# Three weight chunks leave the attention steps of an adaLN layer: VectorE takes four of their pieces, and the first projection runs in passes by operand

## The chip, the cores and the metric

The kernel runs on the 8 cores of one Trainium2 chip. Each core computes 2 of the 16 batches and shares nothing with the others. The metric is the device time of the slowest core in microseconds (us); less is better.

## The reference, cut to what matters

One layer with modulated norms: attention with 16 heads, then a feed-forward with a top-2 choice among 8 low-rank experts.

```python
mod = (silu(c) @ wmod).reshape(16, 6, 1, 256)        # sa, ca, ga, sb, cb, gb; ga and gb kept away from 0
h = layernorm(x) * (1 + ca) + sa                     # x: 16 x 256 x 256
q, k, v = split(h @ w_qkv)                           # 16 heads of 128
probs = softmax(q @ k.T / sqrt(128))
values = einsum('bhqk,bhkd->bhkd', probs, v)         # a sum over queries only: v scaled by column sums
x = x + ga * (values @ w_o)
h = layernorm(x) * (1 + cb) + sb
rw, sel = top_k(softmax(h @ Wg.T), 2)                # rw is normalised over the two
for k in range(2):
    e = sel[:, k]
    x1 = h @ W1.T + (mask_e * (h @ A1)) @ B1         # 896 wide, rank 32 for each expert
    x3 = h @ W3.T + (mask_e * (h @ A3)) @ B3
    x2 = silu(x1) * x3
    out += (x2 @ W2.T + (mask_e * (x2 @ A2)) @ B2) * rw[k]
x = x + gb * out
```

## The kernel before

**Split operands.** Each matmul operand is split into a high half (a ScalarE copy to fp32r, `..._hi`) and a low half (the source less the high half, `..._lo`, a subtraction with both inputs in SBUF), and each product is three matmuls: hi by hi, hi by lo and lo by hi (`three_pass`, lines L135 to L137). Weights come from memory in chunks of 128 x 1024 (`raw_chunk`) and are split in pieces of 128 x 512, two for each chunk. For each piece ScalarE makes the high half (`split_hi`, L831) and GpSimd the low half (`split_lo`, L1389). There are 16 head chunks (qk and vo pieces) and 12 feed-forward chunks (left and right pieces): chunk 0 has the low-rank inputs, chunks 1 to 7 the seven tiles of the up projection, chunks 8 to 11 the down projection.

**Order.** Every engine runs a list that is written out by hand; semaphores that only count up tie the lists together. `PIECES` is the one order in which ScalarE makes high halves; a wait for a piece is a wait for its place in that order. SyncE issues the loads in the order of `CHUNKS`, each into one of three slots (early ones into six), and waits there for the low half of what the slot held before.

**Attention.** 24 steps: 8 heads with both batches (steps 0 to 7), then heads 8 to 15 with batch 0 (steps 8 to 15) and with batch 1 (steps 16 to 23). In a step TensorE does the scores, the projection of a head to come, the column sums and values of the step before (`column_sums`, `project_values`) and the output of the one before that (`project_out`, which waits for `values_lo`). From step 19 on GpSimd runs in each step: `split_values_lo(i - 2)`, `split_wsum_lo(i)`, then at most one piece of a late chunk. In steps 16 to 23 the layer norm, the router and the low-rank inputs of batch 0 are worked in between. `LATE_CHUNKS` is the order l0 to l7 of the chunks 8, 4, 5, 9, 6, 7, 10, 11; they lie where the ring of head weights was.

**Feed-forward.** Seven tiles f for each batch b. TensorE does `up_first(b, f)`, `up_lora(b, f - 1, 1)` and `down(b, f - 2)`; ScalarE the silu and high halves (`split_v_hi`); VectorE `glu_of` and low halves (`split_v_lo`); GpSimd multiplies by the routing weights (`weigh`, L1421) and adds (`add_choices`, L1426). During batch 0 the norm and routing of batch 1 run in between: `statistics2`, `inverse_deviation2` (GpSimd, L1407), `normalise2`, `routing`, `spread_choices` (L1173), `weights` (L1180). TensorE turns the results in `turn_normalised` (L575), `turn_masks` (L595) and `turn_weights` (L603). For tile f = 4 VectorE's order is `split_v_lo(0, 2, 1)`, `split_v_lo(0, 2, 2)`, `glu_of(0, 4, 0)`, `weights(1)`.

**Start.** TensorE multiplies ones by ones (`warm_up`), turns four token blocks, does the first modulation, warms up again and then runs `project_first`.

Of the kernel before, what the change touches and what calls it, by code (L numbers as in the profile page):

```python
# [6 lines left out]
F32 = mybir.dt.float32  # L7
F32R = mybir.dt.float32r
BF16 = mybir.dt.bfloat16
ALU = mybir.AluOpType  # L10
# [7 lines left out]
NB = B // CORES  # L18
# [48 lines left out]
assert len(LATE_CHUNKS) == LATE  # L67
CHUNKS_OF_STEP = [[] for _ in range(NSTEPS)]
for step, chunks in {0: "h2", 1: "h3 h4", 2: "h5 h6", 3: "h7 f0", 4: "h8 h9", 5: "h10 f1", 6: "h11 h12", 7: "h13", 8: "h14", 9: "h15",
                     11: "f2", 13: "f3", 16: "l0", 18: "l1", 20: "l2", 22: "l3"}.items():  # L70
    for c in chunks.split():
        kind, n = c[0], int(c[1:])
        CHUNKS_OF_STEP[step].append(LATE_CHUNKS[n] if kind == "l" else ({"h": "head", "f": "ffn"}[kind], n))
AFTER_STEPS = [LATE_CHUNKS[n] for n in range(4, LATE)]
AFTER_IN_TILE = {2: AFTER_STEPS[0:1], 3: [], 4: AFTER_STEPS[1:2], 5: AFTER_STEPS[2:3], 6: AFTER_STEPS[3:]}


def last_use_of_place(n):
# [24 lines left out]
PIECES = pieces_of(CHUNKS[:1]) + pieces_of(CHUNKS[1:2])  # L103
PIECES += [p for step in PIECES_OF_STEP for p in step] + ffn_pieces(AFTER_STEPS)
AT = {p: n for n, p in enumerate(PIECES)}

# [31 lines left out]
class Memory:  # L140
# [11 lines left out]
    def sem(self, name):  # L152
        return self.ctx.enter_context(self.nc.semaphore(name))
# [21 lines left out]
def layer_kernel(nc, x_tok, x_chan, c_chan, mod_first, mod_rest, heads, ffn, router_w, out):  # L175
    with ExitStack() as ctx:
# [119 lines left out]
        mod_first_loaded, mod_rest_loaded = sem("mod_first_loaded"), sem("mod_rest_loaded")  # L296
        first_qk_loaded = sem("first_qk_loaded")
        raw_loaded = [sem(f"raw_loaded{r}") for r in range(RAW + BORROWED)]
        w_hi_ready, w_lo_ready = sem("w_hi_ready"), sem("w_lo_ready")
        silu_ready_c, mod_ready = sem("silu_c_ready"), sem("mod_ready")  # L300
        mod_copied, mod_rest_copied = sem("mod_copied"), sem("mod_rest_copied")
        gate_step, gates_ready = sem("gate_step"), sem("gates_ready")
# [87 lines left out]

        def chunk_is_there(eng, c, half="ffn right"):

            eng.wait_ge(w_lo_ready, AT[half, c] + 1)

        block = ctx.enter_context(nc.Block())

# [1 line left out]
        @block.sync  # L398
        def _(sp):
            def load_chunk(n):  # L400


                if BEFORE[n] is not None:
                    kind, c = CHUNKS[BEFORE[n]]
                    sp.wait_ge(w_lo_ready, AT["vo" if kind == "head" else "ffn right", c] + 1)
                elif SLOT[n] >= RAW:
                    sp.wait_ge(*((xnT_ready, NB * QT), (h_lo_ready, KT), (mod_ready, 1))[SLOT[n] - RAW])
                kind, c = CHUNKS[n]
                if n == 0:
                    sp.dma_start(raw[0][:, 0:QK], heads[0, :, 0:QK]).then_inc(first_qk_loaded, 16)  # L410
                    sp.dma_start(raw[0][:, QK:CHUNK], heads[0, :, QK:CHUNK]).then_inc(raw_loaded[0], 16)
                    return
                sp.dma_start(raw[SLOT[n]][:], (heads if kind == "head" else ffn)[c]).then_inc(raw_loaded[SLOT[n]], 16)

            for t in range(2):
                rows = slice(t * QT, (t + 1) * QT)
                sp.dma_start(x_sb[:, rows, :], x_tok[:, rows, :]).then_inc(x_loaded[t], 16)
            sp.dma_start(w_first[:], mod_first).then_inc(mod_first_loaded, 16)
            load_chunk(0)
            load_chunk(1)  # L420
            sp.dma_start(w_rest[:], mod_rest).then_inc(mod_rest_loaded, 16)
            load_chunk(2)
            sp.dma_start(x2T[:], x_chan).then_inc(xT_loaded, 16)
            sp.dma_start(wgT[:], router_w).then_inc(wg_loaded, 16)
            for n in range(RAW, len(CHUNKS)):
                load_chunk(n)
            for b in range(NB):
                for k in range(KT):

                    sp.wait_ge(y_ready, KT * b + k + 1)  # L430
                    sp.dma_start(out[:, k, b * S:(b + 1) * S], y_out[:, k, :]).then_inc(stored, 16)
            sp.wait_ge(stored, 16 * KT * NB)
# [3 lines left out]
        def _(pe):  # L436
# [24 lines left out]
            def turn_tokens():  # L461
                pe.wait_ge(ident_ready, 1)
                for t in range(NB * QT):
                    pe.wait_ge(xn_ready, t + 1)
                    for k in range(KT):
                        last = nc.tensor.transpose(ps_s[k][:, t * P:(t + 1) * P], x_sb[:, t, k * P:(k + 1) * P], ident[:])
                    last.then_inc(xnT_ready, 1)
                    if t % QT:
                        warm_up(2)


            def project_first():

                w = [slice(n * DH, (n + 1) * DH) for n in range(2 * KT)]
                pe.wait_ge(w_lo_ready, AT["qk", 0] + 1)
                for k in (1, 0):
                    pe.wait_ge(h_hi_ready[k], 1)
                    for b in range(NB):
                        for t in range(2):
                            for part in (qk_hi, qk_lo):  # L480
                                nc.tensor.matmul(pair_bank(0, b)[:, t], part[:, 0, w[t * KT + k]], h_hi[:, k, b * S:(b + 1) * S],
                                                 start=(k == 1 and t == 0 and part is qk_hi), stop=False, skip_group_check=True)
                for b in range(NB):
                    for k in range(KT):
                        pe.wait_ge(h_lo_ready, k + 1)
                        for t in range(2):
                            last = nc.tensor.matmul(pair_bank(0, b)[:, t], qk_hi[:, 0, w[t * KT + k]], h_lo[:, k, b * S:(b + 1) * S],
                                                    start=False, stop=(k == KT - 1), skip_group_check=True)
                    last.then_inc(proj_ready, 1)

            def project(i, those=None):
                h, _, _ = STEPS[i]

                pe.wait_ge(w_lo_ready, AT["qk", h] + 1)
                for j in those or batches(i):
                    cols = slice(j * S, (j + 1) * S)
                    for t in range(2):
                        for k in range(KT):
                            w = slice((t * KT + k) * DH, (t * KT + k + 1) * DH)
                            last = three_pass(nc, pair_bank(i, j)[:, t], qk_hi[:, h % QK_RING, w], qk_lo[:, h % QK_RING, w],  # L500
                                              h_hi[:, k, cols], h_lo[:, k, cols], k == 0, k == KT - 1)
                    last.then_inc(proj_ready, 1)
# [26 lines left out]
            def project_values(i):  # L529

                at_least(pe, values_lo_ready if i <= FULL else values_ready, i)
                h, _, _ = STEPS[i]

                pe.wait_ge(w_lo_ready, AT["vo", h] + 1)
                cols = columns(i)
                for k in range(KT):
                    w = slice(V_AT - QK + k * DH, V_AT - QK + (k + 1) * DH)
                    last = three_pass(nc, ps_v[:, cols], vo_hi[:, h % VO_RING, w], vo_lo[:, h % VO_RING, w],
                                      h_hi[:, k, cols], h_lo[:, k, cols], k == 0, k == KT - 1)
                last.then_inc(v_ready, 1)  # L540
# [269 lines left out]
        def _(act):  # L810
# [176 lines left out]
            nc.scalar.activation(table_probe[:], tanh_gap[:], ACT.Silu).then_inc(probe_ready, 1)  # L987
            copy_weights(0)
            split_a_hi(0, [2, 3])
            for b in range(NB):  # L990
                q, before, after = b + 1, b > 0, b + 1 < NB
                if before:
# [35 lines left out]
        def _(dve):  # L1028
# [169 lines left out]
            def split_first_a_lo(q, w):  # L1198
# [2 lines left out]
                dve.wait_ge(a_hi_ready, 4 * q + n + 1)  # L1201
                nc.vector.tensor_tensor(a_lo[q][w][0][:], a_masked[n % 2][:], a_hi[q][w][0][:].bitcast(F32), ALU.subtract).then_inc(a_lo_ready[0], 1)

            def glu_of(b, f, k):
                dve.wait_ge(silu_ready[k], FT * b + f + 1)
                dve.wait_ge(up_ready[k], 2 * FT * b + 2 * f + 2)
                at_least(dve, weighted[k], FT * b + f)
                nc.vector.tensor_tensor(glu[k][:], ps_x3[(f + b) % 2][:, 0:S], silu[k][:], ALU.mult).then_inc(glu_ready[k], 1)  # L1208
# [127 lines left out]
            for b in range(NB):  # L1336
# [17 lines left out]
                for f in range(2, FT):  # L1354
# [10 lines left out]
                        weights(q)  # L1365
                    glu_of(b, f - 1, 1)
                    split_v_lo(b, f - 1, 0)
                    if after and f == 3:
                        routing(q, range(3, 12))
                        spread_choices(q)  # L1370
                    if after and f == 4:
                        step_of_masks(q)
                split_v_lo(b, FT - 2, 1)
# [11 lines left out]
        def _(pool):  # L1385
# [76 lines left out]
            split_second_a_lo(0, 0)  # L1462
            split_second_a_lo(0, 1)
            weigh(0, 0, 0)
            for b in range(NB):
                q, after = b + 1, b + 1 < NB
                if b > 0:
                    weigh(b, 0, 0)
                for f in range(1, FT):
# [6 lines left out]
                        split_h2_lo(q)  # L1476
                    if after and f >= 5:
                        split_second_a_lo(q, f - 5)
                    if b == 0 and f >= 2:
                        for piece in ffn_pieces(AFTER_IN_TILE[f])[:-1 if f == FT - 1 else None]:  # L1480
                            split_lo(piece)
                if after:
# [61 lines left out]
```

## Time and profile before

| what | us |
|---|---|
| time, median of 3 runs (lowest, highest) | 256.97 (256.39, 257.18) |
| the profiled execution: time | 256.13 |
| the profiled execution: span of the slowest core (all cores 253.5 to 254.3) | 254.3 |
| TensorE busy in that span | 244.2 (96%) |
| VectorE, ScalarE, GpSimd busy | 172.2, 148.8, 140.7 |

The profile is of one execution, on its slowest core. The span runs from the first to the last instruction; 1.8 us of the profiled execution's time lie around it. The granted clock of TensorE is 1.000 on all cores. A matmul's row begins where the matmul was issued and its end is modelled, so rows of matmuls that follow each other overlap: matmuls of 256 columns are issued 0.118 us apart, and a row shows 0.28.

### The profile page before, as it was taken

The numbers are of one execution on the slowest core, as the hardware profiler recorded it, in microseconds if no ns is written. First come the engines' busy times: TensorE is split into PE (matmuls) and PEld (weight loads), VectorE is DVE, ScalarE is ACT, GpSimd is POOL, SyncE is SP. The second block draws the span as 40 slices with busy tenths as digits, with TensorE's granted clock in tenths as the row PEclk, the third lists the DMA queues.
The fourth block names the chain that finished last, engine by engine and source line by source line (L and its number), as shares of the span: only waits on it lengthen the run. The fifth ranks groups of instructions, "written<-read, shape, count | busy, mean of one in ns | idle before, by whom it ended". The sixth has DMA issues, their size and how long they took to land. (4 is left out here: it accounts for less than half of the span.)

```text
span 254.3 us, 5382 instructions; the slowest of 8 cores (253.5 to 254.3 us)
## 1 busy us (share of the span) xinstructions
PE 244.2 (96%) x1954; PEld 237.4 (93%) x1954; DVE 172.2 (68%) x391; ACT 148.8 (59%) x395; POOL 140.7 (55%) x152
## 2 busy tenths in 40 slices
PE   7999999999999999999798989999999999999994
PEld 7999999999999999999797879999999899999993
DVE  3366787777977778879967865677746675333374
ACT  2276898888887667867595485544455332222231
POOL 2345589888885625625576446673747833333320
PEclk9999999999999999999999999999999999999999
DMA  6998234264550000220220120001000001000001
GB/s 151 295 306 320 89 95 155 86 175 157 140 189 4 0 1 3 82 85 1 85 82 15 70 84 3 1 9 76 0 3 0 3 0 41 4 0 3 3 0 44
DMA packets 5787, 18.19 MB, mean 72 GB/s; under 512 B 896, under 2 KB 1408, under 8 KB 5632
## 3 DMA queue, kind: packets, MB, share of 16 engines
q1 hardware_dynamic: 5616, 17.84, 22.7%
q8 instruction: 16, 0.26, 0.4%
q14 instruction: 11, 0.09, 0.1%
q10 hardware_dynamic: 144, 0.00, 0.0%
HBM read 17.31 MB, written 0.52 MB: 70 GB/s over the span
## 5 line engine op out<-in xcount | busy, mean ns | idle before, releaser
L1398 POOL TENSOR_TENSOR wsum_lo<-wsum,wsum_hi 128x256 fp32r<-128x256 f32 (+1 forms) x24 | 22.2, 927 | 35.6 <-ACT wsum_hi L871 35.6
L1081 DVE TENSOR_REDUCE negmax<-ps_s 128x2 f32<-128x512 f32 x32 | 21.9, 688 | 16.8 <-PE ps_s L137 16.8
L1421 POOL TENSOR_TENSOR first_weighted<-glu,weightT 128x256 f32<-128x256 f32 x14 | 10.3, 737 | 31.3 <-DVE glu L1208 31.3
L1389 POOL TENSOR_TENSOR qk_lo<-raw_chunk,qk_hi 128x512 fp32r<-128x512 f32 x16 | 20.7, 1296 | 9.9 <-ACT qk_hi L831 9.9
L871 ACT CAST wsum_hi<-wsum 128x256 fp32r<-128x256 f32 (+1 forms) x24 | 11.5, 478 | 24.7 <-DVE wsum L1096 24.7
L1389 POOL TENSOR_TENSOR vo_lo<-raw_chunk,vo_hi 128x512 fp32r<-128x512 f32 x16 | 20.8, 1298 | 6.2 <-ACT vo_hi L831 6.2
L854 ACT ACTIVATE probs<-ps_s,negmax 128x256 f32<-128x256 f32 x48 | 22.6, 474 | 2.7 <-DVE negmax L1081 2.7
L1389 POOL TENSOR_TENSOR late_lo<-raw_chunk,late_hi 128x512 fp32r<-128x512 f32 x16 | 21.7, 1365 | 0.0
L135 PE MATMUL ps_o<-values_hi,vo_hi 128*128 128x256 f32 x64 | 18.7, 292 | 3.1 <-POOL values_lo L1402 3.0
L135 PE MATMUL ps_s<-pair_hi 128*128 128x256 f32 x64 | 18.4, 287 | 0.0
L137 PE MATMUL ps_s<-pair_hi,pair_lo 128*128 128x256 f32 x64 | 18.1, 282 | 0.0
L136 PE MATMUL ps_s<-pair_lo,pair_hi 128*128 128x256 f32 x64 | 18.1, 282 | 0.0
L915 ACT CAST v_hi<-second_weighted 128x256 fp32r<-128x256 f32 x14 | 5.7, 406 | 20.9 <-POOL second_weighted L1421 19.6
L136 PE MATMUL ps_o<-values_lo,vo_hi 128*128 128x256 f32 x64 | 17.8, 279 | 0.0
L137 PE MATMUL ps_o<-values_hi,vo_lo 128*128 128x256 f32 x64 | 17.8, 278 | 0.0
L137 PE MATMUL ps_k<-h_hi,qk_lo 128*128 128x256 f32 x60 | 16.8, 280 | 0.0
L137 PE MATMUL ps_q<-h_hi,qk_lo 128*128 128x256 f32 x60 | 16.8, 280 | 0.0
L136 PE MATMUL ps_k<-h_lo,qk_hi 128*128 128x256 f32 x60 | 16.8, 280 | 0.0
L136 PE MATMUL ps_q<-h_lo,qk_hi 128*128 128x256 f32 x60 | 16.8, 280 | 0.0
L135 PE MATMUL ps_k<-h_hi,qk_hi 128*128 128x256 f32 x60 | 16.8, 279 | 0.0
L135 PE MATMUL ps_q<-h_hi,qk_hi 128*128 128x256 f32 x60 | 16.8, 279 | 0.0
L1213 DVE TENSOR_TENSOR v_lo<-second_weighted,v_hi 128x256 fp32r<-128x256 f32 x14 | 8.6, 617 | 12.0 <-ACT v_hi L915 12.0
(290 smaller groups left out, 1022.7 us busy)
## 6 DMA issues: line engine op xcount, KB each, us to landing
raw_chunk<-heads SPq DMA_DIRECT2D x15, 512.0 KB, 5.7
raw_chunk<-ffn SPq DMA_DIRECT2D x12, 512.0 KB, 4.0
mod_rest_sb<-mod_rest SPq DMA_DIRECT2D x1, 1024.0 KB, 11.4
x_sb<-x_tok SPq DMA_DIRECT2D x2, 256.0 KB, 3.7
mod_first_sb<-mod_first SPq DMA_DIRECT2D x1, 512.0 KB, 6.5
raw_chunk<-heads SPq DMA_DIRECT2D x2, 256.0 KB, 7.9
x2T<-x_chan SPq DMA_DIRECT2D x1, 512.0 KB, 14.1
yT<-y_out SPq DMA_DIRECT2D x4, 128.0 KB, 1.9
```

The costliest lines, as they stand in the source:

```text
L135: nc.tensor.matmul(out, w_hi, x_hi, start=first, stop=False, **kw)
L136: nc.tensor.matmul(out, w_hi, x_lo, start=False, stop=False, **kw)
L137: return nc.tensor.matmul(out, w_lo, x_hi, start=False, stop=last, **kw)
L854: nc.scalar.activation(target, ps_s[j][:, t * S:(t + 1) * S], ACT.Exp, bias=negmax[:, n:n + 1], accum_out=rowsum[:, n:n + 1]).then_inc(pro ...
L871: nc.scalar.copy(wsum_hi[:, columns(i)], flat[:, columns(i)]).then_inc(wsum_hi_ready, 1)
L915: nc.scalar.copy(v_hi[k][(f + b) % 2][:], src[:]).then_inc(v_hi_ready[k], 1)
L1081: nc.vector.tensor_reduce(negmax[:, j * QT:(j + 1) * QT], ps_s[j][:].rearrange("p (q s) -> p q s", q=QT), AX.X, ALU.max, negate=True).then ...
L1213: nc.vector.tensor_tensor(v_lo[k][(f + b) % 2][:], src[:], v_hi[k][(f + b) % 2][:].bitcast(F32), ALU.subtract).then_inc(v_lo_ready[k], 1)
L1389: nc.gpsimd.tensor_tensor(lo, source, hi.bitcast(F32), ALU.subtract).then_inc(w_lo_ready, 1)
L1398: nc.gpsimd.tensor_tensor(wsum_lo[:, columns(i)], flat[:, columns(i)], wsum_hi[:, columns(i)].bitcast(F32), ALU.subtract).then_inc(wsum_lo ...
L1421: nc.gpsimd.tensor_tensor(target[:], glu[k][:], weightT[b][:, k, :], ALU.mult).then_inc(weighted[k], 1)
```

## The change

Three chunks (l1, l2 and l3: chunks 4, 5 and 9) no longer have pieces in steps 18 to 23; only l0 is left there, in steps 16 and 17. Chunk 4 is split by ScalarE and GpSimd ahead of the feed-forward loop, on GpSimd behind `weigh(0, 0, 0)`. The high halves of chunks 5 and 9 come behind tile 2's work on ScalarE, and VectorE makes their four low halves: two in tile 2 and two in tile 3, behind `spread_choices(1)`. Chunk 6 moves to tile 3; 7, 10 and 11 keep tiles 4, 5 and 6. In tile 3 of batch 0 GpSimd waits for the end of `spread_choices(1)` ahead of its pieces. `project_first` takes the high weight half with all of h_hi first and waits for the low half only behind that. The pair of warm-up matmuls behind the fourth token block goes.

```diff
-                     11: "f2", 13: "f3", 16: "l0", 18: "l1", 20: "l2", 22: "l3"}.items():
+                     11: "f2", 13: "f3", 16: "l0"}.items():
...
-AFTER_STEPS = [LATE_CHUNKS[n] for n in range(4, LATE)]
-AFTER_IN_TILE = {2: AFTER_STEPS[0:1], 3: [], 4: AFTER_STEPS[1:2], 5: AFTER_STEPS[2:3], 6: AFTER_STEPS[3:]}
+AFTER_STEPS = [LATE_CHUNKS[n] for n in range(1, LATE)]
+AFTER_IN_TILE = {2: AFTER_STEPS[1:3], 3: AFTER_STEPS[3:4], 4: AFTER_STEPS[4:5], 5: AFTER_STEPS[5:6], 6: AFTER_STEPS[6:]}
+VECTOR_CHUNKS = AFTER_IN_TILE[2]
...
+VECTOR_PIECES = ffn_pieces(VECTOR_CHUNKS)
+POOL_AT = {p: n for n, p in enumerate(p for p in PIECES if p not in VECTOR_PIECES)}
...
         def chunk_is_there(eng, c, half="ffn right"):
-            eng.wait_ge(w_lo_ready, AT[half, c] + 1)
+            if (half, c) in VECTOR_PIECES:
+                eng.wait_ge(vector_lo_ready, VECTOR_PIECES.index((half, c)) + 1)
+            else:
+                eng.wait_ge(w_lo_ready, POOL_AT[half, c] + 1)
...
-                    if t % QT:
+                    if t == 1:
                         warm_up(2)
...
-                pe.wait_ge(w_lo_ready, AT["qk", 0] + 1)
-                for k in (1, 0):
-                    pe.wait_ge(h_hi_ready[k], 1)
-                    for b in range(NB):
-                        for t in range(2):
-                            for part in (qk_hi, qk_lo):
+                pe.wait_ge(w_hi_ready, AT["qk", 0] + 1)
+                for part in (qk_hi, qk_lo):
+                    if part is qk_lo:
+                        pe.wait_ge(w_lo_ready, POOL_AT["qk", 0] + 1)
+                    for k in (1, 0):
+                        if part is qk_hi:
+                            pe.wait_ge(h_hi_ready[k], 1)
+                        for b in range(NB):
+                            for t in range(2):
...
             split_a_hi(0, [2, 3])
+            for piece in ffn_pieces(AFTER_STEPS[:1]):
+                split_hi(piece)
...
+            def split_weights_lo(piece):
+                source, hi, lo = split_places(piece)
+                dve.wait_ge(w_hi_ready, AT[piece] + 1)
+                nc.vector.tensor_tensor(lo, source, hi.bitcast(F32), ALU.subtract).then_inc(vector_lo_ready, 1)
...
                     split_v_lo(b, f - 1, 0)
+                    if after and f == 2:
+                        for piece in VECTOR_PIECES[:2]:
+                            split_weights_lo(piece)
                     if after and f == 3:
                         routing(q, range(3, 12))
                         spread_choices(q)
+                        for piece in VECTOR_PIECES[2:]:
+                            split_weights_lo(piece)
...
             weigh(0, 0, 0)
+            for piece in ffn_pieces(AFTER_STEPS[:1]):
+                split_lo(piece)
...
-                    if b == 0 and f >= 2:
+                    if b == 0 and f == 3:
+                        pool.wait_ge(route, ROUTE + 14)
+                    if b == 0 and f >= 3:
                         for piece in ffn_pieces(AFTER_IN_TILE[f])[:-1 if f == FT - 1 else None]:
                             split_lo(piece)
```

## Rows read from the trace of the kernel before

**Rows 1.** The page, part 1: busy time and share of each engine.

```profile
PE 244.2 (96%) x1954; PEld 237.4 (93%) x1954; DVE 172.2 (68%) x391; ACT 148.8 (59%) x395; POOL 140.7 (55%) x152
```

**Rows 2.** Stretches: length, busy time of each engine (instructions), granted clock, DMA.

```profile
120.00:151.00 31.00, 27.22 (x223) 25.72 (x222) 24.28 (x63) 20.04 (x58) 18.01 (x20) 1.00 0.19 54
151.00:199.00 48.00, 47.83 (x403) 47.14 (x400) 31.48 (x69) 24.66 (x58) 30.18 (x31) 1.00 0.06 22
```

**Rows 3.** Waits of TensorE, the whole span: us in total, times, longest.

```profile
PE ps_o L135 <- POOL values_lo L1402: 3.0, 3, 1.4
```

**Rows 4.** Timeline of TensorE around its waits in steps 19 to 23.

```profile
124.22 0.28 PE L137 MATMUL ps_v<-h_hi,vo_lo 128*128 128x256 f32 x1
125.90 0.36 PE L135 MATMUL ps_o<-values_hi,vo_hi 128*128 128x256 f32 x1 [1.40 <-POOL values_lo L1402]
...
138.42 0.36 PE L135 MATMUL ps_o<-values_hi,vo_hi 128*128 128x256 f32 x1 [0.80 <-POOL values_lo L1402]
...
139.57 0.39 PE L135 MATMUL ps_q<-h_hi,early_hi 128*128 128x256 f32 x1 [0.20 <-POOL h_lo L1393]
...
149.85 0.35 PE L135 MATMUL ps_o<-values_hi,vo_hi 128*128 128x256 f32 x1 [0.81 <-POOL values_lo L1402]
```

**Rows 5.** Timeline of GpSimd, steps 18 and 19.

```profile
123.14 0.69 POOL L1407 TENSOR_TENSOR ln_rstd<-ln_vareps,minus_half 128x2 f32<-128x2 f32 x1
123.79 1.28 POOL L1389 TENSOR_TENSOR late_lo<-raw_chunk,late_hi 128x512 fp32r<-128x512 f32 x1
125.02 0.73 POOL L1402 TENSOR_TENSOR values_lo<-values,values_hi 128x256 fp32r<-128x256 f32 x1
```

**Rows 6.** Groups by shape: count, busy us, mean ns (GpSimd, ScalarE, VectorE).

```profile
L1389 POOL TENSOR_TENSOR late_lo<-raw_chunk,late_hi 128x512 fp32r<-128x512 f32 x8 | 10.3, 1290 | 0.0
L831 ACT CAST late_hi<-raw_chunk 128x512 fp32r<-128x512 f32 x8 | 5.0, 619 | 0.0
L1202 DVE TENSOR_TENSOR a_lo<-a_masked,a_hi 128x512 fp32r<-128x512 f32 x4 | 2.7, 687 | 4.4 <-ACT a_hi L903 4.4
```

**Rows 7.** Timeline of VectorE, routing of batch 0 in step 22.

```profile
138.34 1.21 DVE L1160 TENSOR_TENSOR ranked<-equal,first_rank 128x16 f32<-128x16 f32 x1
```

**Rows 8.** The start: timeline of TensorE, then issues with KB and us to landing.

```profile
9.31 0.61 PE L441 MATMUL ps_q<-ones 128*128 128x128 f32 x4
9.75 1.95 PE L457 MATMUL ps_v<-silu_c,mod_first_sb 128*128 128x128 f32 x16
...
mod_first_sb<-mod_first SPq DMA_DIRECT2D x1, 512.0 KB, 6.5
```

**Rows 9.** Feed-forward tiles 0 to 2 of batch 0: GpSimd, VectorE, TensorE.

```profile
156.71 0.73 POOL L1421 TENSOR_TENSOR first_weighted<-glu,weightT 128x256 f32<-128x256 f32 x1
...
160.25 0.70 POOL L1407 TENSOR_TENSOR ln_rstd<-ln_vareps,minus_half 128x2 f32<-128x2 f32 x1 [0.57 <-DVE ln_vareps L1129]
...
160.98 0.99 DVE L1134 TENSOR_SCALAR xn<-ps_s,ln_meanvar,ln_rstd 128x256 f32<-128x256 f32 x2 [0.81 <-POOL ln_rstd L1407]
...
163.08 0.60 PE L575 MATMUL ps_s<-ident,xn 128*128 128x128 f32 x4
```

**Rows 10.** Tiles 3 and 4: VectorE, then TensorE's turn of the weights.

```profile
174.56 0.76 DVE L1173 CAST chosen_by_rank<-onehot 128x512 bf16<-128x512 f32 x2
...
176.40 0.23 DVE L1180 TENSOR_SCALAR weight<-tanh_gap 128x2 f32<-128x2 f32 x2
...
177.75 0.60 PE L603 MATMUL ps_s<-ident,weight 128*128 128x128 f32 x4
```

**Rows 11.** GpSimd and VectorE side by side, tiles 2 and 4.

```profile
166.73 2.71 POOL L1389 TENSOR_TENSOR late_lo<-raw_chunk,late_hi 128x512 fp32r<-128x512 f32 x2
166.77 1.53 DVE L1213 TENSOR_TENSOR v_lo<-second_weighted,v_hi 128x256 fp32r<-128x256 f32 x1 [2.68 <-ACT v_hi L915]
...
178.67 0.86 POOL L1421 TENSOR_TENSOR second_weighted<-glu,weightT 128x256 f32<-128x256 f32 x1 [1.36 <-DVE glu L1208]
178.84 0.97 DVE L1184 TENSOR_TENSOR mask_step<-masks 128x512 bf16<-128x512 bf16 x1
```

More of the change, by code:

```diff
@@ L298, in layer_kernel @@
         raw_loaded = [sem(f"raw_loaded{r}") for r in range(RAW + BORROWED)]
-        w_hi_ready, w_lo_ready = sem("w_hi_ready"), sem("w_lo_ready")
+        w_hi_ready, w_lo_ready, vector_lo_ready = sem("w_hi_ready"), sem("w_lo_ready"), sem("w_lo_by_vector_ready")
         silu_ready_c, mod_ready = sem("silu_c_ready"), sem("mod_ready")
@@ L404, in load_chunk @@
                     kind, c = CHUNKS[BEFORE[n]]
-                    sp.wait_ge(w_lo_ready, AT["vo" if kind == "head" else "ffn right", c] + 1)
+                    if kind == "ffn":
+                        chunk_is_there(sp, c)
+                    else:
+                        sp.wait_ge(w_lo_ready, POOL_AT["vo", c] + 1)
                 elif SLOT[n] >= RAW:
@@ L492, in project @@
                 h, _, _ = STEPS[i]
-                pe.wait_ge(w_lo_ready, AT["qk", h] + 1)
+                pe.wait_ge(w_lo_ready, POOL_AT["qk", h] + 1)
                 for j in those or batches(i):
@@ L532, in project_values @@
                 h, _, _ = STEPS[i]
-                pe.wait_ge(w_lo_ready, AT["vo", h] + 1)
+                pe.wait_ge(w_lo_ready, POOL_AT["vo", h] + 1)
                 cols = columns(i)
```

## The prediction, made before the result was known

> **What bounds the kernel now.** I read the busy times first: TensorE is busy 96% of the span, no other engine over 68% [rows 1]. So an edit can gain only where TensorE stands still, and loses only where it makes TensorE stand. The stretches say where that is: between 120 and 151 us TensorE works 27.22 of 31.00 us, between 151 and 199 us 47.83 of 48.00, both at the full granted clock [rows 2]. The waits of TensorE then name the cause of the first hole: 3.0 us in three waits of the output projection for GpSimd's `values_lo` [rows 3]. Last I read the timeline there. Between issues the holes are longer than the waits shown, since a matmul's row ends 0.16 us behind its issue slot of 0.118. The first is 125.90 - 124.22 - 0.12 = 1.56 us, of which 1.40 is shown [rows 4]. There are seven such holes in steps 19 to 23, the first at 125.90 and the last at 149.85 [rows 4]. Their sum is the stretch's idle time and seven times 0.16: 3.78 + 1.12 = 4.9 us [rows 2].
>
> **Edit 1, six pieces leave steps 18 to 23.** Each takes GpSimd 1.29 us and ScalarE 0.62 us [rows 6]. GpSimd's list has the piece of step i ahead of `values_lo(i - 1)` of the next step, and TensorE's output projection waits for that. In step 19 `values_lo` began at 125.02, right behind the piece, which had followed the inverse deviation of 123.14 [rows 5]. Without the piece it begins where the inverse deviation ends, at 123.86, and TensorE goes on 1.16 us earlier; 0.4 of the 1.56 us stays. The second and third such waits (0.96 us each between issues) are of the same kind, and there nothing else stands behind: `wsum_lo` is done when `values_hi` comes, so both holes close. The fourth row, lora's wait for `h_lo` at 139.57 (0.36), stays with about 0.3: `h_lo` too begins 1.3 us earlier, but TensorE asks for it 2.1 us earlier [rows 4]. The three others are of 0.2 to 0.4 us each, for `values_lo`, the routing masks and `wsum_lo`. The last two hang on VectorE too, where a routing product of 16 elements took 1.21 us beside GpSimd [rows 7] and should take some 0.2 alone, as two instructions of 2 elements take 0.23 [rows 10]; with pieces gone about 0.8 of their 1.0 us goes. At the end the masked low-rank inputs and `values_lo(23)` follow TensorE with the same distance, but for some 0.1. Sum: 4.9 less 0.4, 0.3, 0.2 and 0.15 is **3.85 us gained**. The bounds: 1.9 if VectorE's chain (maximum, row weights, values) takes over each time, and the whole 4.9.
>
> **Edit 2, the start.** The two warm-up matmuls stand from 9.31 to 9.75, and the modulation follows at once [rows 8]. Its weights were issued at 1.65 and landed 6.5 us later, before 9.31 [rows 8]. So modulation begins 0.44 us earlier, and all that hangs on it: the copies of sa and ca, h_hi, the first projection. **0.44 us gained**, at worst nothing. The order by operand gains nothing by itself: the low half of the first piece is there a microsecond ahead of the first projection, since that waits for h_hi. The number of matmuls is the same, the accumulation too. The loads of this stretch are early enough that no engine waits for one behind the first chunk.
>
> **Edit 3, chunk 4 ahead of the loop.** GpSimd's two pieces (2 x 1.29 = 2.6 us) stand behind the `weigh` that ends at 157.44. They push the next weighs and the inverse deviation of batch 1 from 160.25 to about 161.6 [rows 9], as 1.3 of the 2.6 us fill gaps of GpSimd. The normalisation follows its inverse deviation directly (0.81 us idle ahead of it, put down to it) and ends at 163.3 in place of 161.97. TensorE's turn stood at 163.08 [rows 9], so it has 1.1 us of slack and needs 1.4: **0.3 us lost**. Low halves of tile 0 come 1.5 us later, but TensorE asks for them only 2 us behind their old end. ScalarE's two copies (1.2 us) push the first silu, whose product came 1.1 us ahead of its use; the place where TensorE next waits does not move. The load of a slot's next chunk starts behind these pieces and has several us.
>
> **Edit 4, VectorE's four pieces and GpSimd's wait.** The nearest row for a piece on VectorE is `a_lo`, the same shape and operation: 0.69 us, 0.61 from start to start [rows 6]. The two in tile 2 fall into idle time of VectorE (2.68 us ahead of the row at 166.77 [rows 11]), so they cost nothing; without that cover each would be 0.6 us on the chain of tile 3, which waits for TensorE with some 0.6 to spare. ScalarE's four high halves there (2.5 us) delay the high halves of tile 1, with over 2 us to spare. The two in tile 3 stand right behind `spread_choices(1)`, which ended at 175.32 and was followed by two low halves, one glu and `weights(1)` until 176.63; TensorE's turn of the weights stood at 177.75 [rows 10]. That is 1.1 us of slack. Two undisturbed pieces use 1.2: a loss of 0.1 to 0.2, the lower bound.
>
> They are not undisturbed: GpSimd's new wait releases its two pieces of chunk 6 at that very moment. Where both engines subtract from SBUF, VectorE stands until GpSimd's instruction ends: a `v_lo`, half a piece in size, took 1.53 us beside a late piece [rows 11], where the whole of `a_lo` takes 0.69. The engines also take turns: `mask_step` comes right behind a `v_lo` in VectorE's list, yet GpSimd's product of 178.67 got in between, and `mask_step` took 0.97 us, to 0.28 behind GpSimd's end at 179.53 [rows 11]. So I count: end of spreading 175.62 (with the 0.3 lost before), VectorE's piece 0.61, GpSimd's 1.29, VectorE's second 0.55, GpSimd's second 1.29, the first `v_lo` 0.28, and the second, glu and weights 0.9: 180.5. TensorE is ready at 178.05 and starts about 0.15 behind the weights. I take **2.4 us lost** there, as alternating is what the rows show (upper bound 2.6, lower 0.2). Beyond this point the lists stand to each other as before: chunk 7 keeps its tile, and VectorE has its old lead over TensorE again, because TensorE has waited. The Trainium skill, "SBUF — State Buffer", section "Who interferes with whom", says that issue order decides who blocks and that the loser stands for the whole instruction; by that the sum is this one, and if VectorE kept the pair for both its pieces it would be 1.3 us less.
>
> Moved instructions that issue nothing else: the loads of chunks 9, 6, 7, 10 and 11 wait for low halves of the chunks before them in their slots, now partly by VectorE. Each chunk is split again a tile or more behind the release of its slot, a tile being some 7 us of TensorE, and SyncE's list holds nothing else until the outputs.
>
> **Sum.** -3.85 - 0.44 + 0.3 + 2.4 = -1.6 us. The profiled execution took 256.13 us (span 254.3 and 1.8 around it); the median of the runs is 256.97, 0.84 above it. The forecast is 256.97 - 1.6 = **255.4 us**. No change can be told from one of under 0.3%, 0.77 us.
>
> **Rivals.**
> - *VectorE goes first.* It keeps ahead of GpSimd for both pieces, or GpSimd's wake-up comes late; then the weights are 0.1 to 0.2 us late, not 2.4. For it: at spreading's end VectorE's next instruction is already queued, GpSimd must first see a semaphore. Against it: the row of `mask_step` [rows 11]. Time: 256.97 - 4.29 + 0.5 = 253.2.
> - *The attention's gain does not come.* The holes are taken over by VectorE's chain: from 120 to 151 us it is busy 24.28 of 31.00 us [rows 2], and only the half of the holes closes, 1.9 us. Against it: two of the three long waits end with GpSimd directly behind a piece. Time: 256.97 - 1.9 - 0.44 + 2.7 = 257.3, no change.
> - *The clock falls, slower than before.* TensorE's new wait of 2.4 us at 178 is longer than any in the trace, of which the longest (1.56 us) left the granted clock at 1.00 [rows 2, 4]. If it drops to 1.2 GHz, the other level, every microsecond of work costs another until it rises. It decides from 1.6 + 0.8 = 2.4 us of work at the lower level on; with 3.5 us: 258.9. The Trainium skill, "TensorE: Matmul & The Clock Gate", section "HAM oscillation — how this bites in real kernels", tells of a kernel whose waits between groups of matmuls let the clock fall; here the trace shows no fall.
> - *The edits do nothing.* Not possible as a whole: the pieces do leave the queue ahead of `values_lo`.
>
> **How the numbers follow.** Forecast as summed (both losses and most of the gain) 0.48, its own range 254.6 to 256.4; VectorE first, or a stall half as long, 0.30 (252.7 to 254.5); the gain does not come 0.14 (256.4 to 257.8); slower by the clock or a delay in VectorE's routing chain of the same size 0.08. The range leaves out the clock and the edges of the others: 252.9 to 257.2. Faster by over 0.3% (below 256.2): 0.30 and nine tenths of 0.48, 0.74. Same: the rest of the forecast and most of the third case, 0.15. Slower: 0.11.
>
> **What the changed kernel's profile would show.** Edit 1: no wait over 0.5 us for `values_lo` between 120 and 151, TensorE over 97% busy there. Edit 2: modulation at 9.3. Edit 3: a wait of TensorE of 0.2 to 0.5 us for `xn`. Edit 4: VectorE's fourth piece at 1.5 us or more in place of 0.69, and a wait of TensorE for the weights of 2 to 2.6 us (VectorE first: none). I am wrong if the weights are on time, or if values on VectorE replace the waits for `values_lo`.

## The result and the profile after

The changed kernel took 255.94 us (median of 18 runs), the kernel before 256.78 in the same rounds: a ratio of 0.9967, 95% interval 0.9958 to 0.9977. That is 0.84 us less where 1.6 were forecast. The direction and the range held, and of the sum's four terms three hold to within 0.2 us. The start's term did not come, and a cost is missing from the sum that the forecast had only as a rival: TensorE's clock.

The view of all cores first: span in us and mean granted clock, four of the eight. The granted clock is a share of TensorE's full clock, 2.4 GHz.

```profile
core 0: 251.7 us, clock 1.000
core 1: 253.8 us, clock 0.993
...
core 6: 253.2 us, clock 0.993
core 7: 251.9 us, clock 1.000
```

Before, all cores had 1.000 and lay within 0.8 us. Now they fall into two groups, three cores with 0.993 and five with 1.000, and the slowest sets the time. The next rows are of core 1; first the busy times, then the two stretches of [rows 2].

```profile
PE 244.6 (96%) x1950; PEld 237.9 (94%) x1950; DVE 176.6 (70%) x395; ACT 148.4 (58%) x395; POOL 136.7 (54%) x148
```

```profile
120.00:151.00 31.00, 30.46 (x254) 29.38 (x253) 25.31 (x69) 21.34 (x58) 12.14 (x16) 1.00 0.06 18
151.00:199.00 48.00, 45.42 (x367) 44.42 (x365) 34.89 (x67) 23.06 (x57) 32.58 (x33) 0.96 0.13 45
```

TensorE's 3.78 us of idle time between 120 and 151 [rows 2] are now 0.54. In the feed-forward, 0.17 us have become 2.58, and the granted clock of the stretch is 0.96. The waits of TensorE say what stood there, as [rows 3] did for attention:

```profile
PE ps_s L615 <- DVE weight L1194: 2.1, 1, 2.1
...
PE ps_o L138 <- POOL values_lo L1427: 0.3, 1, 0.3
```

The timeline of TensorE, to be held against [rows 4, 9, 10]: the first long wait in attention, the turn of batch 1's normalised tokens, the turn of its weights.

```profile
124.27 0.36 PE L138 MATMUL ps_o<-values_hi,vo_hi 128*128 128x256 f32 x1 [0.26 <-POOL values_lo L1427]
...
158.76 0.33 PE L587 MATMUL ps_s<-ident,xn 128*128 128x128 f32 x1
...
175.71 0.62 PE L615 MATMUL ps_s<-ident,weight 128*128 128x128 f32 x4 [2.06 <-DVE weight L1194]
```

GpSimd in steps 18 and 19, against [rows 5]: the piece is gone, and `values_lo` stands 0.76 us behind the start of the inverse deviation instead of 1.88.

```profile
122.62 0.69 POOL L1432 TENSOR_TENSOR ln_rstd<-ln_vareps,minus_half 128x2 f32<-128x2 f32 x1
123.38 0.74 POOL L1427 TENSOR_TENSOR values_lo<-values,values_hi 128x256 fp32r<-128x256 f32 x1
```

VectorE behind the end of spreading, and GpSimd beside it (for [rows 10, 11]):

```profile
170.29 0.76 DVE L1187 CAST chosen_by_rank<-onehot 128x512 bf16<-128x512 f32 x2
170.97 2.37 DVE L1222 TENSOR_TENSOR late_lo<-raw_chunk,late_hi 128x512 fp32r<-128x512 f32 x2
173.26 1.49 DVE L1233 TENSOR_TENSOR v_lo<-second_weighted,v_hi 128x256 fp32r<-128x256 f32 x1
...
175.34 0.22 DVE L1194 TENSOR_SCALAR weight<-tanh_gap 128x2 f32<-128x2 f32 x2
```

```profile
171.13 3.33 POOL L1414 TENSOR_TENSOR late_lo<-raw_chunk,late_hi 128x512 fp32r<-128x512 f32 x2 [2.16 <-DVE chosen_by_rank L1187]
```

The engines took turns. VectorE's two pieces took 2.37 us where two alone take 1.28 (below), the `v_lo` behind them 1.49, and GpSimd's two 3.33 where the two ahead of the loop took 2.52. The weights were written at 175.56, and TensorE, ready at 173.49 (0.12 us behind the issue of the matmul before), turned them at 175.71, 2.22 us later.

Microsecond by microsecond behind that wait, core 1, the granted clock is the number behind the five engines:

```profile
176.00:177.00 1.00, 1.00 (x11) 1.00 (x9) 1.00 (x2) 0.63 (x2) 1.00 (x2) 0.90 0.94 356
177.00:178.00 1.00, 1.00 (x6) 1.00 (x6) 0.39 (x1) 1.00 (x3) 0.92 (x3) 0.50 0.85 348
...
180.00:181.00 1.00, 1.00 (x9) 1.00 (x9) 0.93 (x1) 0.00 (x0) 0.65 (x1) 0.90 0.00 0
```

The clock fell to 0.50, its 1.2 GHz level, while TensorE was fully busy again, and six or seven matmuls started in a microsecond instead of eleven. It fell after the wait, so the wait is paid for, and then slower work on top. Cores 3 and 6 fell at the same place; the other five had the same wait and did not fall. Between the turn of the weights and the first matmul of the last low-rank product, core 0 needed 71.89 us (175.24 to 247.13), core 1 73.44 (175.71 to 249.15), and the kernel before 71.90 (177.75 to 249.65). The fall costs **1.5 us** on the three profiled cores that have it. Of the 144 core executions of the 18 runs 67 had a mean clock of 0.993, one to six in each run, and the slowest core was one of them in every run. Their median span is 253.6 us, that of the other 77 252.5. These lie 1.1 us apart and not 1.5; why, and why one core falls and its neighbour does not, no run shows.

The table below leaves out runs in which the cores of one die, or of both, ran at a lower clock than the others, as some runs of the kernel before did too: six of e4's seven, four of e10's seven, two of e1's twelve and one of e11's five.

### The profile page after: what moved, and what is told of

Read it like the earlier page. It is cut to its first block, busy times and chain, and to the rows that moved or that the text cites. A ratio compares the mean times of both kernels' runs of the same rounds, so it can differ in the third digit from the quotient of the medians.

```text
span 253.8 us, 5375 instructions; the slowest of 8 cores (251.7 to 253.8 us)
## 1 busy us (share of the span) xinstructions
PE 244.6 (96%) x1950; PEld 237.9 (94%) x1950; DVE 176.6 (70%) x395; ACT 148.4 (58%) x395; POOL 136.7 (54%) x148
## 4 chain that ended last, share of the span: by engine, by line
PE 69%; issue 9%; POOL 9%; DVE 7%; DMA 3%; ACT 1%; SPq 0%; POOLq 0%; DVEq 0%
PE ps_s L138 4%; PE ps_s L140 4%; PE ps_o L138 4%; PE ps_s L139 4%; PE ps_q L138 4%; PE ps_q L140 4%; PE ps_q L139 4%; PE ps_o L140 4%; PE ps_o L139 4%; PE ps_v L138 4%; PE ps_k L138 4%; PE ps_k L140 4%; PE ps_k L139 4%; DMA raw_chunk<-heads 3%; PE ps_v L140 3%
## 5 line engine op out<-in xcount | busy, mean ns | idle before, releaser
L1414 POOL TENSOR_TENSOR late_lo<-raw_chunk,late_hi 128x512 fp32r<-128x512 f32 x12 | 16.8, 1416 | 2.2 <-DVE chosen_by_rank L1187 2.2
L138 PE MATMUL ps_o<-v_hi,late_hi 128*128 128x256 f32 x56 | 16.4, 293 | 0.0
```

Of the source, the lines that this page charges most:

```text
L138: nc.tensor.matmul(out, w_hi, x_hi, start=first, stop=False, **kw)
L1414: nc.gpsimd.tensor_tensor(lo, source, hi.bitcast(F32), ALU.subtract).then_inc(w_lo_ready, 1)
```

## Experiments

All times are medians beside runs of the kernel before on the same chip. "Weights" is the wait of TensorE for `weights(1)`. A core "with a fall" has a mean clock under 0.995.

| kernel | ratio to before (95%) | median us | weights, us | cores with a fall |
|---|---|---|---|---|
| changed | 0.9967 (0.9958 to 0.9977) | 255.94 | 2.06 | 67 of 144 |
| e1 warm-up edit alone | 0.9989 (0.9977 to 1.0001) | 256.53 | none | 1 of 80 |
| e5 both start edits | 0.9993 (0.9968 to 1.0017) | 257.13 | none | 0 of 96 |
| e2 wait filled | 0.9927 (0.9910 to 0.9944) | 255.24 | filled | 0 of 48 |
| e3 GpSimd behind the weights | 0.9851 (0.9833 to 0.9868) | 252.91 | none | 1 of 32 |
| e11 the same again | 0.9842 (0.9824 to 0.9860) | 253.05 | none | 0 of 32 |
| e4 four pieces in tile 2 | one run: 254.19 us | | 0.97 | 0 of 8 |
| e10 three in tile 2 | 0.9907 (0.9880 to 0.9934) | 254.18 | 1.5 | 0 of 24 |
| e6 no wait of GpSimd | 0.9915 (0.9886 to 0.9945) | 254.95 | 0.34, masks 1.29 | 0 of 72 |
| e7 GpSimd makes all | 0.9870 (0.9827 to 0.9912) | 254.07 | masks 1.06 | 0 of 48 |
| e8 = e3, low ranks later | 0.9859 (0.9813 to 0.9904) | 253.3 | none | 1 of 48 |
| e9 = e3, old start | 0.9844 (0.9828 to 0.9860) | 252.96 | none | 0 of 40 |

Among all kernels here but the changed one, 6 of 896 core executions had a fall of that size (three of them in the kernel before).

**e2: does the clock's fall come from the wait, and what does it cost?**

```diff
                 pe.wait_ge(maskT_ready, 2 * q + 2)
+                if q == 1:
+                    for _ in range(9):
+                        nc.tensor.matmul(ps_p[:, 0:P], ones[:], ones[:], start=True, stop=True)
                 pe.wait_ge(route, ROUTE * (q + 1))
```

> The changed kernel with nine more 128-column fp32 matmuls of ones by ones (2.1 us, their result is overwritten) ahead of the turn of batch 1's routing weights, where TensorE stood 2.2 us. Theory (the wait itself costs 2.2 us, and on top of it the granted clock falls to half for some 3.5 us on about half of the cores, which costs those cores 1.1 us): granted clock 1.000 on all 8 cores, all spans near 252.4, time 1 us below the changed kernel, about 254.8 us, ratio to before 0.992. Rival (the clock falls for a reason other than the wait): cores with 0.993 as often as in the changed kernel, and its time.

The nine matmuls do nothing but keep TensorE busy for the 2 us. Core 0 in the same place:

```profile
174.00:175.00 1.00, 1.00 (x12) 1.00 (x11) 1.00 (x3) 0.00 (x0) 0.42 (x1) 1.00 0.54 119
...
177.00:178.00 1.00, 1.00 (x11) 1.00 (x10) 0.34 (x1) 1.00 (x3) 0.92 (x3) 1.00 0.84 246
```

No core fell in 48, and the ratio went from 0.9967 to 0.9927: **1.0 us for the slowest core**, from work that computes nothing. This is less than the 1.5 us of a core: without falls the slowest of eight is itself above the mean core, 253.3 us for 252.6 in e2. The rival is out.

**e3 and e11: GpSimd's pieces away from VectorE's.** GpSimd's wait in tile 3 moves from the end of spreading to the weights.

```diff
-                        pool.wait_ge(route, ROUTE + 14)
+                        pool.wait_ge(route, 2 * ROUTE)
```

> The changed kernel, but in tile 3 GpSimd waits for batch 1's routing weights (VectorE, tile 4) instead of the end of spreading, so its two pieces of chunk 6 no longer stand beside VectorE's third and fourth piece. Theory (the pair of engines takes turns and that makes the wait): VectorE's two pieces 0.6 to 0.7 us each, the wait for the weights 0.1 to 0.2 us instead of 2.2, clock 1.000 on all cores; 2.1 and 1.1 us less than the changed kernel: about 252.7 us, ratio to before 0.984. Rival (the delay only moves: GpSimd's pieces and the weighing behind them are late for tile 5): a new wait of 1 us or more for v_lo or chunk 6 between 178 and 190 us, time 254 or more.

> The kernel in which GpSimd waits for the weights in tile 3, once more, beside the two others on the same chip. Theory: as the first time, ratio to before 0.985, no wait for the weights on any core, clock 1.000.

VectorE, then GpSimd, in e3:

```profile
171.93 1.28 DVE L1222 TENSOR_TENSOR late_lo<-raw_chunk,late_hi 128x512 fp32r<-128x512 f32 x2
173.13 0.42 DVE L1233 TENSOR_TENSOR v_lo<-second_weighted,v_hi 128x256 fp32r<-128x256 f32 x1
...
174.14 0.23 DVE L1194 TENSOR_SCALAR weight<-tanh_gap 128x2 f32<-128x2 f32 x2
```

```profile
174.44 2.72 POOL L1414 TENSOR_TENSOR late_lo<-raw_chunk,late_hi 128x512 fp32r<-128x512 f32 x2 [4.50 <-DVE weight L1194]
```

TensorE's turn of the weights follows the matmul of 174.33 without a wait:

```profile
174.51 0.62 PE L615 MATMUL ps_s<-ident,weight 128*128 128x128 f32 x4
```

The same two pieces take 1.28 us, the `v_lo` 0.42, and the wait for the weights is gone on all eight cores. One constant is worth 3 us: 2 for the wait, 1 for the clock. GpSimd stood idle 4.5 us and was late for nothing: from the turn of the weights on, TensorE needs the same 71.9 us. So the rival (the delay only moves) is out. e11, the same kernel on another occasion, repeats it.

**e4 and e10: fewer pieces behind spreading.** The list of VectorE's pieces is cut at four or at three instead of two; in e4 the loop behind spreading goes.

```diff
-                        for piece in VECTOR_PIECES[:2]:
+                        for piece in VECTOR_PIECES:          # e4; in e10 [:3], and [3:] in tile 3
```

> The changed kernel with all four of VectorE's pieces in tile 2; GpSimd's wait stays. Theory (only the pieces between spreading and the weights cost anything): routing of batch 1 0.5 us later, a wait of 0.2 us for the masks and one of 0.5 for the weights, no fall of the clock; about 253.4 us, ratio 0.987. Rival (VectorE as a whole is full here, so the place of the pieces does not matter): a wait of about 2 us in tile 2 to 4 for routing or low halves, time as the changed kernel.

> The changed kernel with three of VectorE's pieces in tile 2 and one in tile 3, GpSimd's wait as in the changed kernel. Theory (taking turns: each of VectorE's subtractions in tile 3 and 4 waits for one piece of GpSimd): a wait for the weights of 1.5 to 1.8 us, between the 1.0 with none and the 2.1 with two; the clock stays at 1.000 on most cores, as it did at 1.0 and 1.6 us, and falls on few if at all; about 254.0 us, ratio 0.988. Rival (the clock falls at any wait over 1.5 us): cores with 0.993 in every run, time 255.

VectorE in e10 behind spreading:

```profile
173.07 0.68 DVE L1222 TENSOR_TENSOR late_lo<-raw_chunk,late_hi 128x512 fp32r<-128x512 f32 x1
173.67 1.50 DVE L1233 TENSOR_TENSOR v_lo<-second_weighted,v_hi 128x256 fp32r<-128x256 f32 x1
175.09 1.49 DVE L1233 TENSOR_TENSOR v_lo<-both_weighted,v_hi 128x256 fp32r<-128x256 f32 x1
...
176.84 0.22 DVE L1194 TENSOR_SCALAR weight<-tanh_gap 128x2 f32<-128x2 f32 x2
```

The first of VectorE's subtractions goes through at 0.68: it began 0.16 us ahead of GpSimd's first piece (173.23). Each of the next two pays one piece of GpSimd, whichever subtractions they are. So the cost of the place is 0.97, 1.5 and 2.06 us with none, one and two pieces: about half a microsecond for a piece of 0.6, on a base that GpSimd's two pieces alone set. For e4 the expectation had this base at half its size (0.5 us for the weights, 0.2 for the masks; it was 0.97 and under 0.1). At 1.0 and 1.5 us the clock stays, on 8 and 24 cores. e4 has one run, and e10 three, with late loads in one of them (TensorE waited 1.7 us for the first modulation's weights on the slowest core); their times say less than their waits.

**e6: GpSimd's wait removed.**

```diff
-                    if b == 0 and f == 3:
-                        pool.wait_ge(route, ROUTE + 14)
```

> The changed kernel without GpSimd's wait for the end of spreading in tile 3. Theory (each subtraction or product of routing stands until GpSimd's piece ends): routing's last part takes 1.5 to 2.5 us more, a wait of about 1 us for the masks and 0.5 to 1 us for the weights, each shorter than the 2.2 us of the changed kernel, so the clock stays at 1.000; about 255 us or a little less, ratio 0.991. Rival (the pieces are through before routing needs VectorE): no wait over 0.3 us, time near 253.

```profile
169.90 1.21 DVE L1180 SCALAR_TENSOR_TENSOR logits_rest<-onehot,logits 128x16 f32<-128x16 f32 x1
...
171.35 1.02 DVE L1170 TENSOR_TENSOR equal<-logits_rest,top 128x16 f32<-128x16 f32 x1
```

Two routing instructions of 16 elements (0.17 alone) last until a piece of GpSimd ends, as in [rows 7]. TensorE's waits are 1.29 us for the masks and 0.34 for the weights:

```profile
173.84 0.62 PE L607 MATMUL ps_s<-ident_bf,chosen_by_rank 128*128 128x128 bf16 x8 [1.29 <-DVE chosen_by_rank L1187]
...
176.28 0.62 PE L615 MATMUL ps_s<-ident,weight 128*128 128x128 f32 x4 [0.34 <-DVE weight L1194]
```

Their sum is 0.4 us less than 2.06, but the time is 1.3 us better than the changed kernel's (0.9915 against 0.9967), because after two shorter waits the clock stayed, on all 72 cores. The wait that the change added to protect routing made the kernel slower than no wait at all.

**e7: GpSimd makes VectorE's four pieces, on top of e3.**

```diff
-VECTOR_CHUNKS = AFTER_IN_TILE[2]
+VECTOR_CHUNKS = []
...
-                    if b == 0 and f >= 3:
+                    if b == 0 and f >= 2:
                         for piece in ffn_pieces(AFTER_IN_TILE[f])[:-1 if f == FT - 1 else None]:
```

> The kernel in which GpSimd waits for the weights in tile 3, but with the four pieces of chunks 5 and 9 made by GpSimd in tile 2 instead of by VectorE. Theory (beside a piece of GpSimd each low half and routing product of VectorE stands, so giving pieces to VectorE pays): low halves of tile 1 take 1.3 to 1.5 us each, routing ends a microsecond later, a wait of 0.7 to 1 us for the masks; 0.8 us above the kernel with VectorE's pieces, about 253.7 us, ratio 0.988. Rival (where the pieces are made is free as long as they leave attention): the same time as that kernel, 0.985.

```profile
165.07 1.34 DVE L1233 TENSOR_TENSOR v_lo<-second_weighted,v_hi 128x256 fp32r<-128x256 f32 x1 [2.85 <-ACT v_hi L927]
166.33 1.50 DVE L1233 TENSOR_TENSOR v_lo<-both_weighted,v_hi 128x256 fp32r<-128x256 f32 x1
...
169.28 1.25 DVE L1233 TENSOR_TENSOR v_lo<-first_weighted,v_hi 128x256 fp32r<-128x256 f32 x1
```

Three low halves pay for GpSimd's 5.4 us of pieces, and the masks come 1.06 us late. From the turn of batch 1's residual to that of its weights, TensorE needs 21.2 us on every core, 20.1 in e3. So VectorE's part in the change is worth 1.1 us, if GpSimd keeps away from it afterwards. The mean span of all cores agrees (2.8 us under the kernel before, e3's 3.9); the ratios of the slowest core, 0.9870 and 0.9851, differ by 0.5 us only, with intervals that overlap.

**e1, e5 and e9: the start.** e1 is the kernel before with one line changed, e5 adds the passes by operand as in the change's diff, and e9 is e3 with both undone.

```diff
-                    if t % QT:
+                    if t == 1:
                         warm_up(2)
```

> The kernel before with one edit: the pair of warm-up matmuls behind the fourth token block is gone. Theory (the start is a chain through the first modulation, worth 0.44 us): TensorE's first modulation at 9.3 instead of 9.75 us, first projection near 12.7, and 0.4 to 0.5 us less at the end, ratio 0.998. Rival (the start's gain is made up later by the loads, or needs the order by operand): no change at the end, with the first score matmuls of step 0 or a later step where they were.

> The kernel before with both edits of the start: without the pair of warm-up matmuls, and with the first projection in passes by operand. Theory (the order by operand gives nothing where the first chunk lands early, and hides the wait for its low half, 0.8 us on one core of the run with the warm-up edit alone, where it lands late): no core waits for the low half of the first piece; first projection within 3.4 us of the modulation on nearly every core; ratio to before 0.998, some 0.1 us under the kernel with the one edit. Rival (the order is worth nothing anywhere): ratio as with the one edit, 0.999, and cores whose first projection begins early stand in the middle of it.

> The kernel in which GpSimd waits for the weights in tile 3, with both edits of the start undone (the pair of warm-up matmuls is back, the first projection interleaves high and low weights). Theory (on the slowest core the start is set by the landing of the first loads, so its edits are worth 0.1 to 0.3 us in the median): 0.2 us above the same kernel with the edits, about 253.2 us, ratio 0.986. Rival (the 0.44 us of the single core's trace is there for the slowest core too): 0.4 us or more above.

With e9 at 0.9844 and its twins with the edits at 0.9851 and 0.9842, the edits are worth nothing that these runs can tell; e1 has 0.1%, an interval that reaches zero. The mean core says the same: its span is 250.46 us in e9 and 250.41 in e11. The expectations had more: 0.998 for e1 and e5, 0.986 for e9. The cores show why. The first modulation began between 8.75 and 9.75 us on the eight cores of the kernel before, and between 8.49 and 9.85 in e1, on the mean core 0.3 us earlier. But the first projection, which needs the first chunk too, began at 12.87 on the mean core of both, and on e1's last core at 13.73, against 13.15. On e1's slowest core, ScalarE and TensorE:

```profile
11.72 0.62 ACT L831 CAST qk_hi<-raw_chunk 128x512 fp32r<-128x512 f32 x1 [7.49 <-DMA raw_chunk<-heads]
12.24 0.16 ACT L933 COPY modT<-ps_v 128x4 f32<-128x4 f32 x1
...
13.73 0.39 PE L481 MATMUL ps_q<-h_hi,qk_hi 128*128 128x256 f32 x1 [0.83 <-POOL qk_lo L1389]
```

The first chunk's high half stands ahead of the copies of sa and ca in ScalarE's list, and here its load came 1.7 us later than in the trace before (`qk_hi` at 10.00). Whether the order by operand helps such a core stays open: no core of e5 had a late chunk. In e6, which has that order, the first projection began 1.93 us behind the start of a late `qk_hi` (core 6), here 2.01, a difference of 0.1 us.

**e8: the same idea at 199 us.** On top of e3, GpSimd waits for `v_lo` of the sum before its low halves of the low-rank inputs.

```diff
                     if after and f >= 5:
+                        pool.wait_ge(v_lo_ready[2], FT * b + f)
                         split_second_a_lo(q, f - 5)
```

> The kernel in which GpSimd waits for the weights in tile 3, and in tiles 5 and 6 GpSimd's low halves of the low-rank inputs also wait for VectorE's last low half of the tile before (v_lo of the sum), which TensorE waited for at 199 us in every kernel so far (0.6 us). Theory (this wait is of the same kind: the low half stands until GpSimd's subtraction ends): that low half takes 0.42 instead of 1.25 us, the hole of 0.62 us closes; about 252.3 us, ratio 0.983. Rival (GpSimd's last pieces are then late for TensorE): a wait of 0.5 us or more for late_lo or a_lo behind 199 us, same time or more.

A miss. That low half takes 0.43 us as hoped, and its wait of TensorE is gone. But the pieces behind it now stand beside the next tile's low half:

```profile
199.94 1.47 POOL L1414 TENSOR_TENSOR late_lo<-raw_chunk,late_hi 128x512 fp32r<-128x512 f32 x1
```

```profile
200.46 1.24 DVE L1233 TENSOR_TENSOR v_lo<-both_weighted,v_hi 128x256 fp32r<-128x256 f32 x1 [0.19 <-ACT v_hi L927]
```

```profile
201.75 0.39 PE L138 MATMUL ps_v<-v_hi,late_hi 128*128 128x256 f32 x1 [0.45 <-DVE v_lo L1233]
```

TensorE waits 0.5 us there and twice 0.2 elsewhere; from the weights on core 0 needs 72.3 us, 71.9 in e3. The wait moved, and 0.4 us came on top.

The best version is e3 (or e11, e9), 1.5% under the kernel before and 1.2% under the changed one.

## Why the prediction was right where it was, and where it was not

The terms are read between the same places of the two profiled executions, core 2 before and core 1 after; "the turn" of something is the start of its first matmul.

- *Attention, -3.85.* From the value projection at 84 us to the turn of batch 1's residual, TensorE needed 73.65 us before (84.29 to 157.94) and 69.67 after (83.79 to 153.46), and within 0.1 us of that on every core: **-3.98**. The residues were as counted, 0.42 us at 124.27 for 0.4. Right, and the rival that VectorE's chain takes over is out.
- *The start, -0.44.* Mis-sized: 0 to 0.3 us on the slowest core. The steps that failed are "landed before 9.31" and "early enough that no engine waits for one behind the first chunk": one core's loads said nothing of the slowest of eight. On e1's slowest core the first chunk was late, on e5's the modulation's weights (1.1 us). Even the core whose rows were read, core 2, began its first projection at 13.18 in the changed kernel and at 13.15 before.
- *Chunk 4, +0.3.* From the turn of the residual to that of the normalised tokens 5.30 us for 5.14: +0.16. The mechanism held at half the size; the wait for `xn` of 0.2 to 0.5 us that was to be seen was 0.15 between issues.
- *VectorE's four pieces and GpSimd's wait, +2.4.* From there to the turn of the weights 16.95 us for 14.67: **+2.28**. The alternating is what e3, e4 and e10 show part by part. Its count is not the 2.4 that went into the sum, though: weights at 180.5 and a start 0.15 behind them, against ready at 178.05, are 2.6 us, which the prediction calls its upper bound, and no reason is given for the 0.2 taken off. From the end of spreading (171.05) to the end of the weights (175.56) the run took 4.51 us where 4.9 were counted. So 2.4 lies within 0.1 us of the measured term in part by luck. "VectorE goes first", given 0.30, is out beyond the first instruction.
- *The clock.* This is the term that the sum lacked. It was priced as an outer rival on the ground that a hole of 1.56 us had left the clock at 1.00; but the forecast itself made a hole of 2.4, and no row bore out that a longer one would too. The rival had the place and the mechanism. Its price (3.5 us of work at the lower level) was too high: the level lasted 3.4 us, in which TensorE lost 1.5 us. That the fall differs from core to core, and is then read off the slowest of eight, was not seen. That the time stayed in the range, which left the clock out, is therefore luck in part: the forecast allowed for no fall, and it came, but cheap. By the Trainium skill, "TensorE: Matmul & The Clock Gate", section "HAM oscillation — how this bites in real kernels", waits between groups of matmuls bring the clock down and the next group pays; the trace agrees, on three of its eight cores, at 1.5 us each.

On a core without a fall the sum is -0.3 - 3.98 + 2.44 = -1.8, as 252.5 us stands against 254.3 for the median core of the kernel before in the runs beside e1 to e8; -1.6 was forecast. The -0.3 is how much earlier the eight profiled cores came to the value projection at 84 us on average (83.64 for 83.95); e9 and e11 show less for the start. On core 1, early by 0.50 there, it is -0.50 - 3.98 + 2.44 + 1.54 = -0.5, its 253.8 against 254.3. The slowest core of a run is always one with a fall, so the time shows -0.84.

## What to carry to other kernels

When work is taken off one queue, follow it to where it lands: which instructions of the other engine stand behind it there, and who waits for those. Two engines that take turns cost each other one instruction's time each turn, so their work should be laid one behind the other, with a wait on the end of the chain that matters and not on the middle of it. A wait of the busiest engine can have a second price, the clock, so two short ones may be cheaper than one long one, as e6 shows; and on eight cores an event that half of them have is nearly certain in the slowest. A gain at the start that is read from one core's loads has to be read on all of them.

## What the runs showed of the hardware

- The granted clock of TensorE fell to 0.50 behind a wait of 2.06 us (2.22 between issues) on three of the eight profiled cores, for some 3.4 us; 67 of 144 core executions have the mean clock of such a fall. Behind waits of 1.4 us and less, and of 1.5 us (24 cores), no fall stood at that place; with the wait filled by matmuls of ones by ones, none on 48.
- VectorE's instructions with two SBUF inputs, of 16 elements as of 512, take turns with GpSimd's subtractions one for one: 0.17 us became 1.21 (e6), 0.42 became 1.50 (e10). A `TENSOR_SCALAR` of two elements was held too: in e4 `weights(1)` took 0.97 us instead of 0.23.

```profile
174.56 0.97 DVE L1194 TENSOR_SCALAR weight<-tanh_gap 128x2 f32<-128x2 f32 x2
```

- The first loads land at different times on the eight cores: the first modulation, which follows them, began between 9.02 and 11.58 us in one execution (e5), between 8.5 and 11.6 over all profiled ones.
